# An attention kernel's opening re-ordered: where the expert weights land and are turned, what is awaited when, and who adds three biases

**Profiler page.** How to read it: one execution, slowest core, us unless ns; L and a number is a source line. 1 busy time by engine, 2 the same in 40 slices (tenths; PEclk the granted TensorE clock), 3 DMA queues, 4 the chain that set the end, 5 groups by cost and what they waited for, 6 DMA issues and landing times. The chain is left out here.

```text
span 5263.4 us, 121608 instructions
## 1 busy us (share of the span) xinstructions
PE 4658.4 (89%) x34686; PEld 3252.0 (62%) x34686; DVE 4036.3 (77%) x14232; ACT 3171.8 (60%) x10273; POOL 2510.5 (48%) x3026
## 2 busy tenths in 40 slices
PE   4588888888879888887899999899999998999998
PEld 3344444444444444443688888666666666888887
DVE  3899999999989999999588888655555555888886
ACT  3688888888868888887222222377776774222222
POOL 1466666666656666677444444311111112444444
PEclk6566666666666666666899999999999999999999
DMA  2000000000000000000334444100000001344444
GB/s 70 10 14 10 13 10 13 13 10 13 10 10 13 10 13 11 12 13 7 66 81 81 81 87 89 39 12 11 11 11 10 10 10 36 81 81 89 87 83 97
DMA packets 358576, 188.40 MB, mean 36 GB/s; under 512 B 190691, under 2 KB 346886, under 8 KB 358150
## 3 DMA queue, kind: packets, MB, share of 16 engines
q1 hardware_dynamic: 358150, 183.55, 17.3%
HBM read 147.04 MB, written 11.01 MB: 30 GB/s over the span
## 5 line engine op out<-in xcount | busy, mean ns | idle before, releaser
L854 ACT ACTIVATE junk<-SS,nt 128x256 bf16<-128x256 f32 x3072 | 1516.8, 502 | 141.8 <-POOL nt L482 96.8
L494 POOL TENSOR_SCALAR gone<-SS,mid 128x256 bf16<-128x256 f32 x1024 | 1184.7, 1172 | 628.3 <-DVEq L1041 483.4
L1204 POOL TENSOR_TENSOR f_hid<-f_g_m,f_cbs 128x256 f32<-128x256 f32 x1024 | 743.7, 726 | 852.8 <-DVE f_g_m L1449 656.9
L1304 ACT ACTIVATE f_th<-bank 128x256 f32<-128x256 f32 x1088 | 417.1, 383 | 1149.1 <-PE bank L1235 1149.1
L1234 PE MATMUL bank<-f_xTf,wgT 128*128 128x256 f32 x2176 | 692.8, 400 | 52.3 <-DVE f_g_m L1449 36.4
L1850 DVE TENSOR_REDUCE nmxb<-bank 128x2 f32<-128x512 f32 x512 | 329.6, 686 | 476.0 <-PE bank L1622 475.9
L1235 PE MATMUL bank<-f_xTf,wuT 128*128 128x256 f32 x2176 | 651.5, 381 | 0.0
L1266 PEld LDWEIGHTS bank<-wdT,f_hid 128*128 128x128 f32 x4096 | 601.6, 191 | 67.0 <-POOL f_hid L1204 12.7
L1266 PE MATMUL bank<-wdT,f_hid 128*128 128x128 f32 x4096 | 629.7, 276 | 10.5 <-POOL f_hid L1204 10.4
L854 ACT ACTIVATION_READ_ACCUMULATOR junk<-SS,nt 128x1 f32 x3072 | 597.0, 194 | 0.0
L644 PE MATMUL bank<-k,q 32*128 32x256 f32 x2048 | 422.8, 547 | 166.8 <-DVE SS L968 163.1
(11 more groups left out here) (232 smaller groups left out, 7849.0 us busy)
## 6 DMA issues: line engine op xcount, KB each, us to landing
f_cbs<-f_shares SPq DMA_DIRECT2D x512, 256.0 KB, 5.8
q4x<-q SPq DMA_DIRECT2D x64, 256.0 KB, 2.4
k4x<-k SPq DMA_DIRECT2D x64, 128.0 KB, 2.1
qrow<-q_rows SPq DMA_DIRECT2D x512, 8.0 KB
q_rows<-qTb SPq DMA_DIRECT2D x32, 128.0 KB, 1.7
out_dram<-xres SPq DMA_DIRECT2D x4, 1024.0 KB, 9.3
q4x<-max_rows SPq DMA_DIRECT2D x128, 4.0 KB
f_shares<-f_combT SPq DMA_DIRECT2D x64, 32.0 KB, 1.4
```

The lines of the kernel that those rows point to most:

```text
L494: last = pool.tensor_scalar(gone[:, h % 4, i, :], SS[:, (u - lag) % 4, c, :], mid[:, (u - lag) % 4, 0, c:c + 1], 0.0, ALU.subtract, ALU.min)
L854: nc.scalar.activation(junk[:, c % 2, :], SS[:, uu % 4, c, :], ACT.Sign, bias=bias(c), accum_out=acc[:, k, uu % 4, c:c + 1]).then_inc(s["s ...
L1204: pool.tensor_tensor(hid[:, e % NBUF, :], g_m[:, e % NBUF, :], cbs[:, par, e, :], ALU.mult).then_inc(s["hid"], 1)
```

**Starting point.**

- time, median of 3 runs: 5267.58 us (5265.76 to 5270.42)
- time of the profiled execution: 5265.15 us
- its span: 5263.4 us
- TensorE busy: 4658.4 us (89%)
- VectorE busy: 4036.3 us (77%)
- ScalarE busy: 3171.8 us (60%)
- GpSimd busy: 2510.5 us (48%)
- mean granted TensorE clock: 0.825 of full speed

**Task.**

```python
# x is (32, 256, 128) float32; 16 heads of 8; 32 experts of inner size 64
x = x + attn_a(layernorm(x))          # the stage that the change touches
x = x + ffn(layernorm(x))             # uses the expert weights w_gate, w_up, w_down
x = x + attn_b(layernorm(x))
x = x + ffn(layernorm(x))

def attn_a(x):
    q, k, v = heads(x @ W_qkv.T + b_qkv)
    scores = einsum('bhid,bhjd->bhij', q, k) * 128 ** -0.5
    # of each row of 256 scores only the largest int(256 * 0.3) = 76 stay
    attn = softmax(scores where among the row's top 76, else -inf)
    return (attn @ v) @ W_out.T + b_out
```

**Change tried.** The expert weights (3 MB) no longer have a staging tile of their own: they land in slots 2 and 3 of `SS`, and their 48 transposes are done in the first step of attention a, four to a PSUM bank, with one copy of 128x512 by VectorE for each bank. The first block now awaits only the other weights; the first two batch elements of x have a transfer and a semaphore of their own, and the rest of x and the position table are awaited in step 2. The position table's 16 transfers are issued in the second block. Vectors b_q, b_v and b_out are broadcast to all partitions and added by GpSimd instead of by one-row matmuls. VectorE's check of the flags is moved from behind the scores' copies to behind the next two instructions of the threshold search.

```diff
...
+        bnat = sb("bnat", [P, 1])
+        bq = sb("bq", [P, D])
...
+        SS = ab("SS", [P, NB4, GT, T])
+
+        spare = SS[:, 2:4, :, :].rearrange("p a t k -> p (a t k)")
+        stage = spare[:, 0:3 * EB * P].rearrange("p (w k c) -> p w k c", w=3, k=EB)
+        pext = spare[0:HD, 3 * EB * P:3 * EB * P + 2 * T + J]
+        WGROUPS = 3 * EB // 4
         sctx = ctx.enter_context(ExitStack())
...
         s_x = sem("s_x")
+        s_xr = sem("s_xr")
+        s_stage = sem("s_stage")
+        s_gw = sem("s_gw")
...
             def _(sp):
-                sp.wait_ge(s_setv, 1)
                 for i, w in enumerate((W_qkv[0:P, :], W_qkv[P:2 * P, :], W_qkv[2 * P:3 * P, :], W_out,
                                        Wq, Wk, Wv, Wp, sh_gate, sh_up, sh_down)):
                     sp.dma_start(nat[:, i, :], w).then_inc(s_w, 16)
                 sp.dma_start(gnat[:, :], gate_w).then_inc(s_w, 16)
                 sp.dma_start(pnat[:, :, :], pos.rearrange("(k p) d -> p k d", p=P)).then_inc(s_w, 16)
-                sp.dma_start(bv[:, :], b_qkv[2 * D:3 * D].rearrange("(a n) -> a n", a=1)).then_inc(s_w, 16)
-                sp.dma_start(bo[:, :], b_out.rearrange("(a n) -> a n", a=1)).then_inc(s_w, 16)
-                sp.dma_start(gbias[:, :], gate_bias.rearrange("(a n) -> a n", a=1).to_broadcast([P, NE])).then_inc(s_w, 16)
+                sp.dma_start(xres[:, 0:2 * HALVES, :], x_dram[:, 0:2 * HALVES, :]).then_inc(s_x, 16)
+                sp.wait_ge(s_setv, 1)
                 for e in range(2):
                     for g in range(4):
                         row = PAD32 * g + PAD16 * e
                         sp.dma_start(bqs[row:row + HD, :, e], b_egd[0, e, g], allow_slow_non_contiguous=True).then_inc(s_w, 16)
-                sp.dma_start(stage[:, 0], w_gate.rearrange("e i h -> (e i) h").rearrange("(k p) h -> p k h", p=P)).then_inc(s_w, 16)
-                sp.dma_start(stage[:, 1], w_up.rearrange("e i h -> (e i) h").rearrange("(k p) h -> p k h", p=P)).then_inc(s_w, 16)
-                sp.dma_start(stage[:, 2].rearrange("h k (e i) -> h (k e) i", e=2), w_down.rearrange("e h i -> h e i")).then_inc(s_w, 16)
-                for c in range(4):
-                    n = BATCH * HALVES // 4
-                    sp.dma_start(xres[:, c * n:(c + 1) * n, :], x_dram[:, c * n:(c + 1) * n, :]).then_inc(s_x, 16)
-                sp.wait_ge(s_pext, 1)
-                for n in range(2 * J):
-                    j = n % J
-                    sp.dma_start(px[HD * n:HD * n + HD, :], pext[:, J - 1 - j:J - 1 - j + T + (A - 1) * J]).then_inc(s_px, 16)
-                sp.wait_ge(s_px, 16 * 2 * J)
-                sp.wait_ge(s_x, 16 * 4)
+                sp.dma_start(bnat[:, :], b_qkv[0:D].rearrange("(n a) -> n a", a=1), allow_slow_non_contiguous=True).then_inc(s_w, 16)
+                sp.dma_start(bq[:, :], b_qkv[0:D].rearrange("(a n) -> a n", a=1).to_broadcast([P, D])).then_inc(s_w, 16)
+                sp.dma_start(bv[:, :], b_qkv[2 * D:3 * D].rearrange("(a n) -> a n", a=1).to_broadcast([P, D])).then_inc(s_w, 16)
+                sp.dma_start(bo[:, :], b_out.rearrange("(a n) -> a n", a=1).to_broadcast([P, D])).then_inc(s_w, 16)
+                sp.dma_start(gbias[:, :], gate_bias.rearrange("(a n) -> a n", a=1).to_broadcast([P, NE])).then_inc(s_w, 16)
+                sp.dma_start(stage[:, 0], w_gate.rearrange("e i h -> (e i) h").rearrange("(k p) h -> p k h", p=P)).then_inc(s_stage, 16)
+                sp.dma_start(stage[:, 1], w_up.rearrange("e i h -> (e i) h").rearrange("(k p) h -> p k h", p=P)).then_inc(s_stage, 16)
+                sp.dma_start(stage[:, 2].rearrange("h k (e i) -> h (k e) i", e=2), w_down.rearrange("e h i -> h e i")).then_inc(s_stage, 16)
+                n = (BATCH - 2) * HALVES // 3
+                for c in range(3):
+                    k = slice(2 * HALVES + c * n, 2 * HALVES + (c + 1) * n)
+                    sp.dma_start(xres[:, k, :], x_dram[:, k, :]).then_inc(s_xr, 16)
...
                 pe.wait_ge(s_const, 1)
-                pe.wait_ge(s_w, 16 * 27)
-                jobs = ([nat[:, i, :] for i in range(11)]
-                        + [stage[:, w, k, :] for w in range(3) for k in range(EB)])
-                for n, src in enumerate(jobs):
-                    if n % 4 == 0 and n >= 16:
-                        pe.wait_ge(s_trc, n // 4 - 3)
-                    last = nc.tensor.transpose(bank[(n // 4) % 4][:, (n % 4) * P:(n % 4 + 1) * P], src, ident[:, :])
-                    if n % 4 == 3 or n == len(jobs) - 1:
+                pe.wait_ge(s_w, 16 * 26)
+                for n in range(11):
+                    last = nc.tensor.transpose(bank[n // 4][:, (n % 4) * P:(n % 4 + 1) * P], nat[:, n, :], ident[:, :])
+                    if n % 4 == 3 or n == 10:
                         last.then_inc(s_tr, 1)
...
+            @block.scalar
+            def _(act):
+                act.wait_ge(s_tr, 4)
+                nc.scalar.copy(gwT[:, :], bank[5][:, 0:NE]).then_inc(s_gw, 1)
+                act.wait_ge(s_gw, 1)
...
-                flat = [wgT, wuT, wdT]
...
-                nc.vector.tensor_copy(gwT[:, :], bank[4][:, 0:NE])
...
+                def biased_rows(n):
+
+                    wait(pool, s["m0c"], n + 1)
+                    pool.sem_inc(s["pgate"], 1)
+                    pool.tensor_tensor(qtok[:, :, :], qtok[:, :, :], bq[:, :].unsqueeze(1).to_broadcast([P, HALVES, D]), ALU.add).then_inc(s["qrows"], 1)
+
+                front(0)
...
-                front(0)
+                biased_rows(5)
                 guess(0, 0)
                 own.end()
...
                     if runs(t):
                         move(0, "u1", nt0[:, par, 8 * (u % 2):8 * (u % 2) + 8, :].rearrange("p h i -> p (h i)"), nt[:, 0, :])
+                    if not even and ahead:
+                        biased_rows(m0_before(bb, "qtok"))
                     if runs(t, 2):
                         wait(pool, s["okay"], t - 1)
                     outsiders(2, (0, 1))
@@ -521,7 +524,14 @@
                         wait(pool, s["m0c"], m0_before(bb - 1, "v") + 1)
                         wait(pool, s["pv"], 4 * (t - 2))
                         pool.sem_inc(s["pgate"], 1)
-                        pool.tensor_copy(vaug4[:, par, :, :, 0:HD].rearrange("p t h d -> p (t h) d"), vraw[:, :, :]).then_inc(s["vput"], 1)
+                        pool.tensor_tensor(vaug4[:, par, :, :, 0:HD],
+                                           vraw[:, :, :].rearrange("p (t h) d -> p t h d", t=HALVES),
+                                           bv[:, :].rearrange("p (h d) -> p h d", d=HD).unsqueeze(1).to_broadcast([P, HALVES, H, HD]),
+                                           ALU.add).then_inc(s["vput"], 1)
+                        wait(pool, s["xn"], bb + 1)
+                        pool.sem_inc(s["pgate"], 1)
+                        rows = xrow2(bb)
+                        pool.tensor_tensor(rows, rows, bo[:, :].unsqueeze(1).to_broadcast([P, HALVES, D]), ALU.add).then_inc(s["biased"], 1)
                     if u == 3:
                         own.end()
...
             def _(sp):
-                sp.dma_start(bnat[:, :], b_qkv[0:D].rearrange("(n a) -> n a", a=1), allow_slow_non_contiguous=True).then_inc(s["inid"], 16)
-                sp.dma_start(bq[:, :], b_qkv[0:D].rearrange("(a n) -> a n", a=1)).then_inc(s["inid"], 16)
-                sp.wait_ge(s["inid"], 32)
+                sp.wait_ge(s_pext, 1)
+                for n in range(2 * J):
+                    j = n % J
+                    sp.dma_start(px[HD * n:HD * n + HD, :], pext[:, J - 1 - j:J - 1 - j + T + (A - 1) * J]).then_inc(s_px, 16)
 
...
             def _(pe):
-                pe.wait_ge(s["ini"], 3)
-                pe.wait_ge(s["inid"], 32)
...
                 def values(n):
                     use0(n)
                     for h in range(HALVES):
-                        nc.tensor.matmul(M0[:, h * P:(h + 1) * P], xT[:, h * P:(h + 1) * P], wvT[:, :], start=True, stop=False)
-                        last = nc.tensor.matmul(M0[:, h * P:(h + 1) * P], ones1[:, :], bv[:, :], start=False, stop=True)
+                        last = nc.tensor.matmul(M0[:, h * P:(h + 1) * P], xT[:, h * P:(h + 1) * P], wvT[:, :], start=True, stop=True)
                     last.then_inc(s["m0"], 1)
...
                 def q_rows(n):
                     use0(n)
                     for h in range(HALVES):
-                        nc.tensor.matmul(M0[:, h * P:(h + 1) * P], xT[:, h * P:(h + 1) * P], wqT_a[:, :], start=True, stop=False)
-                        last = nc.tensor.matmul(M0[:, h * P:(h + 1) * P], ones1[:, :], bq[:, :], start=False, stop=True)
+                        last = nc.tensor.matmul(M0[:, h * P:(h + 1) * P], xT[:, h * P:(h + 1) * P], wqT_a[:, :], start=True, stop=True)
                     last.then_inc(s["m0"], 1)
...
+                pe.wait_ge(s["ini"], 3)
...
+                    def turn_weights(groups):
+
+                        for n in groups:
```

(145 more changed lines are left out.)

**Outcome.** Change in run time: -1.4%.

The changed kernel took 5189.0 us (median, 5186.9 to 5199.9) beside 5266.7 us (5262.2 to 5270.4) for the kernel before on the same chip: a ratio of 0.9857, 95% interval 0.984 to 0.9874, or 77.7 us less by the medians and 75 us by the ratio. The span of the profiled execution fell from 5263.4 to 5185.5 us.

A forecast was written before the change was run, and what follows sets the result against it. It took the first block's barrier to hold up the opening and a nearly always busy VectorE to fill the steady steps. 5267.6 less 23 (opening) and 30 (flag check) gave about 5215 us, range 5180 to 5248.

The forecast's parts named there:

- The opening: Before attention a's steady steps: an earlier barrier and smaller savings, less 3 us charged to step 0, give 23 us.
- The barrier behind the first block: In the opening: attention begins at 33 us instead of 53.3, limited by SyncE's issuing of the input; 20 us saved.
- the table load and the bias matmuls: In the opening: the load moved into the first block saves 1.3 us, q's and v's matmuls dropped about 2 us.
- The weights' transposes and copies: In step 0: 48 transposes and 12 copies, charged 3 us because ScalarE's counts limit that step.
- The check: Steady steps: flags read while VectorE works on two queued instructions; 0.5 us a step counted, 30 us.
- the 60 us: Steady steps: the most the moved flag reading could save, up to 1.0 us a step over 62 steps.
- The step that failed: Steady steps: TensorE's relief and GpSimd's three additions, about 2 us a batch element, were let cancel.
- The way to a slower kernel: GpSimd's additions and later masks delay thresholds 1.5 us a step, 96 us over 64 steps: 5311 us; slower 0.03.

**Why the prediction was right in its range and wrong in two terms.**

**The main cause of the outcome.** The largest part of the 77.7 us comes from two parts of the change that need each other: the check of the flags moved behind two queued instructions of VectorE, and the bias matmuls taken from TensorE. With the new opening alone the kernel took 5260.9 us; with the check moved in addition 5257.6 us; with the biases off TensorE in addition, and the check where it was, 5241.4 us; with both 5189.0 us. As ratios to the kernel before these are 0.998, 0.9964, 0.9945 and 0.9857: the check alone brings 8 us, where the two intervals overlap, the biases alone 18, both 65. Even the 18 us are doubtful as a gain of the steps: the trace of the opening alone has 17.5 us more in a later stage with unchanged code than that of the kernel before, and in the profiled executions 52 steps of attention a took 1928.9 us with the opening alone, 1939.6 with the check moved, 1935.5 with the biases off TensorE, and 1889.5 with both. And where the whole change was kept and only one-row matmuls of zeros were put back on TensorE, the kernel took 5246.6 us (0.9974), 62 us more by the ratios.

**Why they need each other.** In the kernel before, VectorE lost 50.3 us of 52 steps at the check and 41.5 us waiting for score matmuls. With the check moved and the biases still on TensorE, the check's loss fell to 18.6 us, but VectorE's wait for TensorE's matmuls rose from 35.9 us (opening alone) to 80.9: it only came earlier to wait for TensorE. With the biases off TensorE as well this wait was 38.9 us. Taking only the biases off cut the wait to 7.5 us, but the idle time at the check and for GpSimd rose by 17.8 us together, and the instruction behind the check took 18.4 us longer; of these increases the runs show the sizes and not the reason.

**The opening, forecast at 23 us: right, 22.7 us by step 3, with smaller errors that cancel.** The barrier behind the first block was put at 33 us because SyncE's issuing of the input sets it; it came at 35.6 us, so 17.7 us were saved and not 20, and SyncE's issuing did set it, 12.8 us after all else was done. Between the first statistics and ScalarE's first count 4.6 us were saved (38.9 us before, 34.3 after) where 3.3 were forecast for the table load and the bias matmuls. The weights' transposes and copies were charged 3 us and cost 3.5. But in time over whole executions the opening alone gave only 11 us by the ratio. In its trace attention a ends 20.5 us earlier, and a later stage with unchanged code takes 17.5 us longer, which wasn't foreseen and isn't explained.

**The check, forecast at 30 us of a possible 60: the mechanism was right, the size was not.** VectorE's queued instructions do cover the reading of the flags: its idle time there fell from 50.3 to 15.3 us in 52 steps, and with the check alone put back the changed kernel took 5241.4 us, 46 us more by the ratios. The forecast halved the 60 us because TensorE and ScalarE have little slack. Where the bias matmuls stay on TensorE, the check was indeed worth little, 21 us in the kernel before and 8 with the new opening; with them gone it was worth 46. So 30 us fits neither case, and that it lies between them is luck. The forecast also counted only the idle time. The instruction behind the check became shorter too, 378.3 instead of 398.3 us in 52 steps, with GpSimd's masks no longer starting beside it.

**The step that failed: that the dropped bias matmuls and GpSimd's additions cancel.** They don't. The matmuls took 105.0 us of TensorE in 52 steps (36.6 for the output, 35.6 for v, 32.8 for q), 2.0 us a step on an engine for which VectorE was already waiting, and putting them back, GpSimd's additions gone, cost 56 us by the ratios. GpSimd's additions take 56.6 us in the same steps, where one of them replaces a copy of 10.2 us, and cost nothing that shows: with two of the three left out the kernel took 5199.9 us, no faster. The forecast did say that TensorE had little slack, and halved the check's worth for it; it should have seen that the same change hands TensorE that slack. The steps were forecast to bring 30 us and brought about 52, so 5215 us was 26 us too high, while 5189.0 us lies in the range of 5180 to 5248.

**The way to a slower kernel**, that GpSimd's additions and the later release of its masks would delay the thresholds by 1.5 us a step, hardly came about: ScalarE's wait for the threshold before its counts grew only from 54.1 to 66.6 us in the 52 steps, 0.24 us a step. The moved check does make VectorE wait for GpSimd, 11.9 us in these steps instead of 0.8; with the check alone moved in the kernel before it is 11.9 us too.

**What to carry to other kernels.**

VectorE was busy 91% and TensorE 86% of the 52 steps before, and what was saved on the one turned into waiting for the other. So where two engines are both this full, list for the engine that ends the step both its own losses and its waits, and value two edits together: here, with the new opening, 8 and 18 us alone and 65 together, and in the traces of the 52 steps nothing alone. Work moved from an engine that is waited for to one that isn't can pay even though it isn't gone: here 105 us of matmuls in 52 steps became 46 us more on GpSimd, and this was worth 56 us of the kernel's time. A read of a flag by the sequencer did better behind two queued instructions (15.3 us idle instead of 50.3), and what it releases did better not to start beside an instruction that reads the same memory (0.88 us instead of 1.10). Look also at when the flag is written: a flag that came 0.15 us behind VectorE's last copy left 1.5 us idle, an earlier one 0.3 to 0.6.

**What the runs showed of the hardware that was not expected.**

- In one trace four successive steps with the same work took 143.4 us at a mean granted TensorE clock of 0.75 and 146.8 us at 0.64, and such stretches lasted several iterations. With the one-row matmuls of zeros on TensorE ten executions lay between 5218.2 and 5281.4 us; with them gone four lay between 5186.9 and 5199.9. Four and ten are few, so that the load makes the spread isn't shown. The Trainium skill's page "TensorE: Matmul & The Clock Gate", under "Part 1: The HAM clock gate", has two levels of the clock and lets them depend on how busy TensorE has been lately. The traces agree that there are two levels in alternation: eight passes of a score pair take 2.08 us at 0.5 and 1.13 us at 1.0. They don't show that less work lowered it, for with 105 us less on TensorE the mean over the 52 steps was 0.67 against 0.66.
- The pair of instructions right behind the check took 1.10 us with GpSimd's masks starting 0.27 us into it, and 0.88 us with the masks behind it. The 44 pairs with no mask beside them took 0.86 to 0.88 us. The loss of 0.22 us is far less than a mask's 1.14 us.
- With the opening alone changed, attention b took 1005.7 us against 988.2 and 987.9 us in the kernels before and after, with the same code, at a granted clock of 0.97 against 0.98. This is open.
